# Expert stage of a state-space and mixture-of-experts layer: another place in the round for the input load and for the choice of place and weight

### What does this kernel compute?

```python
x = x + _layernorm(_L0_ffn_ref(_layernorm(x, axis=-1), ...), axis=-1)

def _L0_ffn_ref(hidden_states, gate_w, experts_w1, experts_w2, shared_gate_up, shared_down):
    x = hidden_states.reshape(-1, orig_shape[-1])
    probs = jax.nn.softmax(x @ gate_w.T, axis=-1)
    topk_w, topk_idx = jax.lax.top_k(probs, K)
    topk_w = topk_w / jnp.sum(topk_w, axis=-1, keepdims=True)
    combine = jnp.sum(jax.nn.one_hot(topk_idx, E, dtype=x.dtype) * topk_w[..., None], axis=1)
    h = jax.nn.silu(jnp.einsum('th,eih->tei', x, experts_w1))
    y = jnp.einsum('tei,ehi->teh', h, experts_w2)
    routed_out = jnp.einsum('teh,te->th', y, combine)
    gu = x @ shared_gate_up.T
    g, u = jnp.split(gu, 2, axis=-1)
    return (routed_out + jax.nn.silu(g) * u @ shared_down.T).reshape(orig_shape)
```

### What does the change do?

In ScalarE's round the load of an input tile with its two waits moves from the end to the start, with the same tile numbers. In VectorE's round the choice of place and weight of tile n+3 moves from the end to the second place, ahead of the silu product of n+2, behind a wait for the scatter addresses of tile n-1, which VectorE itself makes.

```diff
@@ VectorE's round
                     keep_xT(n + 3, (q + 3) % WIDE)
+                    dve.wait_ge(s["targets"], done(n, 1))
+                    pick(n + 3, (q + 3) % WIDE)
                     silu(n + 2, (q + 2) % WIDE)
                     targets(n, q, it)
-                    pick(n + 3, (q + 3) % WIDE)
@@ ScalarE's round
                     n = WIDE * it + q
+                    act.wait_ge(s["weight"], done(n + 2))
+                    act.wait_ge(s["turned"], done(n + 2))
+                    load_x(n + 2 + WIDE, (q + 2) % WIDE)
                     tanh(n + 2, (q + 2) % WIDE)
                     keep_hT(n + 1, (q + 1) % WIDE)
                     act.wait_ge(s["y"], done(n))
                     act.wait_ge(y_scattered[q], 16 * it + 16)
                     nc.scalar.activation(ys[:, q], ps_y[q % 2][:, 0:H], ACT.Identity, scale=weight[:, q]).then_inc(s["y_kept"], 1)
-                    act.wait_ge(s["weight"], done(n + 2))
-                    act.wait_ge(s["turned"], done(n + 2))
-                    load_x(n + 2 + WIDE, (q + 2) % WIDE)
```

### What did one profiled run look like?

How to read it: one execution, slowest core, us unless ns; L and a number is a source line. 1 busy time by engine, 2 the same in 40 slices (tenths; PEclk the granted TensorE clock), 3 DMA queues, 4 the chain that set the end, 5 groups by cost and what they waited for, 6 DMA issues and landing times. The chain is left out here.

```text
span 1802.7 us, 42551 instructions
## 1 busy us (share of the span) xinstructions
PE 1468.6 (81%) x11754; PEld 1128.5 (63%) x11755; DVE 1178.7 (65%) x4493; ACT 789.1 (44%) x2166; POOL 655.5 (36%) x680
## 2 busy tenths in 40 slices
PE   4759999999999999955867740788888988889797
PEld 3547777777677777733444520677777777777686
DVE  3348998989989889847788852455555555555222
ACT  3536666665666565522323110344444444444111
POOL 5221322223222233202677775344333444443100
PEclk9969999999999899866978875899999999999899
DMA  4122222332223322201232332545445555554585
GB/s 131 46 94 95 93 93 93 118 114 93 93 93 122 110 93 93 94 25 56 87 127 100 109 110 84 166 152 160 154 149 161 155 165 157 159 155 136 205 295 201
DMA packets 103877, 222.55 MB, mean 123 GB/s; under 512 B 18706, under 2 KB 62356, under 8 KB 103828
## 3 DMA queue, kind: packets, MB, share of 16 engines
q1 hardware_dynamic: 47056, 127.15, 21.9%
q0 software_dynamic: 20352, 57.37, 8.4%
q10 hardware_dynamic: 36420, 37.44, 7.7%
HBM read 97.51 MB, written 124.39 MB: 123 GB/s over the span
## 5 line engine op out<-in xcount | busy, mean ns | idle before, releaser
L1529 POOL DMA_INDIRECT y_rows<-p_y,p_to x228 | 218.6, 959 | 329.6 <-ACT p_y L1684 293.6
L1579 PE MATMUL p_y<-p_w,p_hT 88*128 x912 | 235.5, 380 | 0.0
L1561 PE MATMUL p_h<-p_w,p_xT 128*128 x920 | 192.2, 332 | 50.1 <-DVE p_xT L1608 25.8
L1324 POOL DMA_INDIRECT x_rows<-row,scatter_to x192 | 189.4, 986 | 100.0 <-issue 56.5
L1661 ACT ACTIVATE p_th<-p_h 128x176 f32<-128x176 f32 x230 | 72.9, 317 | 331.8 <-PE p_h L1561 318.9
L1632 DVE SCALAR_TENSOR_TENSOR p_h<-p_th,p_h 128x176 f32<-128x176 f32 x230 | 77.7, 338 | 201.5 <-ACT p_th L1661 200.9
L704 POOL TENSOR_TENSOR small<-small,c_minus_half 128x1 f32<-128x1 f32 x32 | 17.6, 550 | 498.5 <-DVE small L823 498.5
L1561 PEld LDWEIGHTS p_h<-p_w,p_xT 128*128 128x128 f32 x920 | 138.6, 191 | 82.6 <-issue 79.1
L640 ACT ACTIVATE xbd<-xdt 32x128 f32<-32x128 f32 x512 | 157.1, 307 | 68.1 <-DVE xdt L770 62.5
L1579 PEld LDWEIGHTS p_y<-p_w,p_hT 88*128 88x128 f32 x912 | 155.4, 190 | 12.5
L724 DVE SCALAR_TENSOR_TENSOR acc<-xw,c_conv_w,acc 128x128 f32<-128x128 f32 x480 | 146.8, 356 | 22.5 <-ACT acc L609 17.9
(11 more groups left out here) (252 smaller groups left out, 3042.4 us busy)
## 6 DMA issues: line engine op xcount, KB each, us to landing
x_rows<-fill SPq DMA_DIRECT2D x128, 479.5 KB, 5.1
p_xe<-x_rows ACTq DMA_DIRECT2D x234, 137.0 KB, 2.2
p_y<-y_rows SPq DMA_DIRECT2D x32, 768.0 KB, 5.6
p_w<-in_w SPq DMA_DIRECT2D x128, 176.0 KB
p_x<-in_x SPq DMA_DIRECT2D x16, 512.0 KB, 3.8
xin<-in_x SPq DMA_DIRECT2D x32, 128.0 KB, 2.1
out<-p_res ACTq DMA_DIRECT2D x8, 512.0 KB, 3.2
y_rows<-p_y,p_to POOLq DMA_INDIRECT x228, 2.4
```

What stands on the lines that cost most here:

```text
L1324: nc.gpsimd.indirect_dma_start(tok["x_rows"], bass.IndirectOffsetOnAxis(ap=tok["scatter_to"][:, r, t, k:k + 1], axis=0), tok["row"][:, r, ...
L1529: pool.indirect_dma_start(y_rows, bass.IndirectOffsetOnAxis(ap=to[:, q], axis=0), ys[:, q], None)\
L1561: last = nc.tensor.matmul(ps_h[q % 2][:, 0:EI], xT[:, q % 2, k * TILE:(k + 1) * TILE], w1[:, bass.ds(buffer, 1), k * EI:(k + 1) * EI].rear ...
L1579: last = nc.tensor.matmul(ps_y[q % 2][:, 0:H], hT[:, q % 2, k * TILE:(k + 1) * TILE], w2[:, bass.ds(buffer, 1), k * H:(k + 1) * H].rearran ...
```

### What were the times without the change?

| | |
|---|---|
| time, median of 3 runs | 1799.32 us (1797.64 to 1809.03) |
| the profiled execution: its time, its span | 1804.54 us, 1802.7 us |
| TensorE busy | 1468.6 us, 81% of the span |
| VectorE busy | 1178.7 us, 65% |
| ScalarE busy | 789.1 us, 44% |
| GpSimd busy | 655.5 us, 36% |
| mean granted TensorE clock | 0.926 |

### What did the forecast say?

The prediction took TensorE to bound the expert stage; of 54 us by rounds or 58 us of idle time it took about 40 us, so 1799 - 40 = 1759 us, range 1740 to 1792.

### Faster or slower?

The kernel now needs 3.8% less time.

The kernel with the change takes 1733.85 us (median of 4 runs, 1731.16 to 1739.74), the kernel before 1801.66 us (4 runs). The ratio is 0.9624, with a 95% interval of 0.9581 to 0.9667: 68 us less.

A forecast was written before the change was run, and what follows sets the result against it.

The forecast's parts named there:

- TensorE bounds the stage and waits for late inputs: Expert stage: TensorE busy 87% of 50 us, then 19.51 of 20 us; waits of 46.3 us before first product, 11.3 us before turning.
- the issue time behind a late input is a register read: TensorE behind a late turning: the next weight load came 0.94 us later, on register loads the sequencer could not run ahead with.
- The size, about 40 us: Expert stage: gain taken as two thirds to three quarters of the estimated 54 or 58 us.
- two sums: Expert stage: 0.25 us times 215 rounds is 54 us; TensorE's idle time at the two places is 58 us.
- that discount: Expert stage: only two thirds to three quarters of the gain taken, since new weights still share the DMA engines.
- each load comes about 2.2 us sooner: ScalarE's input load: turned by one whole round to the next tile, so issued about 2.2 us sooner.
- Nothing is added: Expert stage rounds: ScalarE's cyclic order stays, the load is that of the next tile, and the change adds nothing.
- the two choices ahead of silu delay nothing: VectorE's round: the choices, the first 226 ns, fit into a wait for tanh of 0.89 us a round.
- The way to the other side: VectorE's choices wait for ScalarE's kept output, end after tanh, silu slips up to 0.2 us a round: 1842 us; slower 0.07.

### Why was the prediction right in direction and too small in size?

**The main cause of the measured 68 us.** About once per expert, the load of an input tile went out some 0.5 us behind the first of the two loads of the next expert's weights, and its tile was turned only some 3.4 us after the issue (3.57 us in one case on the timeline), which was too soon by a few tenths of a microsecond. TensorE then waited for it, and since its program reads the expert's number into registers only behind that wait, the first product waited for the register read as well: 1.34 us from the late turning to the product. The change issues the same load a round earlier, never less than 4.5 us ahead of its turning, and inside the stage no turning waits for its input. Of the 68 us, 49 lie between turning and first product and 19 ahead of the turning. Three runs show the cause. With the order of the kernel before and the weights of 60 of the 64 experts cut to 16 partitions, so that the input had the DMA engines more to itself, the kernel took 1749.0 us instead of 1801.6. With only TensorE's register read put ahead of the wait for the input, it took 1752.5 us. With the load alone moved up, and its page number read ahead of its waits, it took 1738.3 us, against 1733.9 us of the full change.

**That TensorE bounds the stage and waits for late inputs** was right. DMAs of different engines meet: the trace had the weights issued by SyncE at 1258.17 us and the late input by ScalarE at 1258.65 us, and input loads issued within about a microsecond of a weight load landed after 3.3 us in the median (where the trace has it), the others after 2.2 us. By the Trainium skill, "DMA: Bandwidth & Descriptors", section "Issuing engines are not separate DMA queues", DMAs started by the scalar, sync or gpsimd engine run on the same 16 DMA engines and interleave; the run with cut weights agrees, as it removed 53 us without touching an order.

**That the issue time behind a late input is a register read** was right, and the runs give its size: 0.95 us of the 1.34 us between turning and product went away with the read put ahead (0.39 us left), and with it 49 us of the kernel. In the kernel before, the profile had put 25.8 us of the first product's waits down to VectorE's copy of the turned input; that copy is of the tile just turned, which this product doesn't take, and the wait went away with the copy left as it was.

**The size, about 40 us, was the step that failed.** The prediction had two sums, 54 us if every round ran like an undisturbed stretch and 58 us of TensorE's idle time at two places, and took two thirds to three quarters of them, because new weights would still share the DMA engines. The kernel gained 68 us. The largest part of the miss is that discount, 14 to 18 us: the weights and the input do still share the DMA engines (an input load next to a weight load landed after 3.4 us in the median in the kernel after, where the trace has it), but a load that is turned 4.5 us or more after its issue has room for it, and nothing supported the discount. Both sums were also too small. In the first, the round that the stage could reach was put at 2.14 us, from 28 ScalarE instructions in 20 us, a count too coarse for it; by the 116 TensorE matmuls in the same 20 us and 12 a round it was 2.07 us, and the stage after shows 2.08 us. The 0.25 us a round that it multiplied by 215 has no row either: its own two rounds, 2.42 and 2.14 us, differ by 0.28 us, which makes 60 us. The stage went from 2.37 to 2.08 us, 0.296 us for each of 230 rounds, 68 us. The second sum counted idle time alone: over the stage idle time fell by 51.6 us and busy time by another 16.4 us, for the same matmuls, as matmuls overlap less behind a pause.

**That each load comes about 2.2 us sooner** was too much when measured against its use: from issue to turning it was 3.7 us in the median before and 5.0 us after, 1.3 us more. That was enough, as the slowest landing on record after is 3.6 us.

**"Nothing is added"** was wrong for ScalarE's part, though it does not show in the sum. Turned by a round, the load waits for a choice that VectorE makes only at the end of the round just before it. With ScalarE's part alone the kernel took 1859.1 us, 57 us more than before: tanh, silu, choice, load and next tanh made a loop of 2.51 us, in which 0.78 us lay between the choice's end and the load's issue, mostly a register read behind the wait (0.17 us with the read ahead of it). VectorE's part breaks that loop, as the choice is made ahead of silu. The new wait is still there in the full change: ScalarE stood at the choice 214 times, 209 us in all. It costs nothing there, as TensorE's round is 2.08 us all the same.

**That the two choices ahead of silu delay nothing** was right: VectorE's part alone took 1801.6 us, a ratio of 1.0003 (0.9980 to 1.0026). The way to the other side, in which they would hold silu up to 1842 us, did not come about.

**What stays open.** The kernel with cut weights stays some 15 us above the full change. The stage takes 10 us more in it (488.2 us from first to last turning, against 478.0), with hardly any wait of TensorE named by the trace. By the starts on the timelines, 8.6 us of this lie between turning and first product: the register read started less than 0.7 us ahead of the turning in 46% of the rounds, against 26% in the full change. No run tests whether that is the reason.

### What carries over to other kernels?

A producer that is late by a few tenths of a microsecond costs more than its wait if the consumer's queue holds a register read behind that wait: look at what follows the wait in program order, and read registers ahead of it. A load wants its lead measured against the slowest landing, here the one right behind the weights, and not against the median. Price a stall by whole rounds with and without it, counted by the busiest engine's instructions, for idle time leaves out the overlap that is lost; and when a load is turned by a round, follow the loop of its new waits.

### What did the runs show of the hardware?

- The median time from issue to landing of the input load is 2.2 us before and after, and says nothing of the loads that mattered: those next to a weight load landed after 3.3 us in the median before. The median of the group hides a tail that cost 68 us. In the kernel with ScalarE's load alone moved up, the input loads next to a weight load went out ahead of it instead of 0.5 us behind it, and where the trace has their landing it came after 2.3 us in the median. The views of the input tile say, for the kernel before and for the kernel after:

```profile
DMA to landing us min/median/max: 2.0/2.2/4.1
```

```profile
DMA to landing us min/median/max: 2.0/2.2/3.6
```

- Reading one number from SBUF into TensorE's registers took 302 ns, with register operations of about 151 ns behind it, in the view of that line in the kernel before:

```profile
L1500 PEldq FUSED_REGOPS  x458: 42/151/168, 1132.6 to 1677.4; - x153
L1500 PEldq TENSOR_LOAD <-tile x230: 297/302/734, 1131.8 to 1677.0; - x115
L1500 PEldq SEQ_ASSERT  x230: 18/18/32, 1132.9 to 1677.6; - x115
```

  ScalarE's page number took 278 ns in the same kind of view. By the Trainium skill, "DMA: Bandwidth & Descriptors", section "Latency and other measured facts", a `tensor_load` has a floor of about 600 ns. The instruction is half of that here, and the measurement decides; with the operations behind it the exposed time was 0.95 us on TensorE and 0.61 us (0.78 - 0.17) on ScalarE.
- In all traces of this case the first product started 1.03 us or more after the start of its register read. In a round without a stall nearly all of it is hidden, as the sequencer works ahead: a read started at 1258.8 us while TensorE had the second product to do (1.03 us from 1258.69), and the product that needed it started at 1259.85, 0.29 us behind its turning. With the full change, moving the read ahead changed nothing (1736.9 against 1733.9 us).
